# A mixture-of-experts block on eight cores: the last shared down stage summed in the banks of the last projection, its weights loaded earlier, result rows refilled singly, and weight casts spread differently

**Profiler page.** How to read it: one execution, slowest core, us unless ns; L and a number is a source line. 1 busy time by engine, 2 the same in 40 slices (tenths; PEclk the granted TensorE clock), 3 DMA queues, 4 the chain that set the end, 5 groups by cost and what they waited for, 6 DMA issues and landing times.

```text
span 2142.7 us, 30816 instructions; the slowest of 8 cores (2102.2 to 2142.7 us)
## 1 busy us (share of the span) xinstructions
PE 1839.1 (86%) x10408; PEld 925.0 (43%) x10408; DVE 546.4 (26%) x1242; ACT 847.0 (40%) x1458; POOL 572.7 (27%) x643
## 2 busy tenths in 40 slices
PE   5978898899996698998988989998899989891476
PEld 2544554446643344443444444444444434440132
DVE  0334444434357101200210021012002200211883
ACT  0434554105220353454444444553454445440035
POOL 2001100000020343443433433443344434310000
PEclk9989999899999899999999999999999999996799
DMA  9899998799853659689797995997877987879872
GB/s 152 155 178 126 121 122 108 119 121 124 129 107 71 123 124 177 147 177 206 156 223 164 195 195 124 215 214 149 169 186 170 202 179 171 161 162 230 277 246 118
DMA packets 97924, 347.88 MB, mean 162 GB/s; under 512 B 41576, under 2 KB 45032, under 8 KB 81008
## 3 DMA queue, kind: packets, MB, share of 16 engines
q0 software_dynamic: 83312, 292.26, 74.9%
q1 hardware_dynamic: 14464, 53.66, 7.5%
HBM read 972.08 MB, written 93.85 MB: 497 GB/s over the span
## 4 chain that ended last, share of the span: by engine, by line
PE 59%; DMA 29%; DVE 4%; issue 3%; ACT 2%; SPq 1%; POOL 1%; DVEq 0%; ACTq 0%; POOLq 0%
DMA w2s<-w,widx 14%; PE pB L628 14%; PE pA L606 11%; PE pC L526 7%; DMA wkh<-wk 7%; PE pC L512 7%; PE pA L453 5%; DMA yt<-yr 3%; PE pA L355 3%; DMA x0b<-xkv 2%; PE pA L495 2%; DVE ysum L1183 2%; PE pT L616 1%; PE pT L594 1%; DMA w1s<-w,widx 1%
## 5 line engine op out<-in xcount | busy, mean ns | idle before, releaser
L892 DVE TENSOR_TENSOR acc<-acc,pC 128x512 f32<-128x512 f32 x256 | 174.1, 687 | 1085.3 <-PE pC L526 965.1
L628 PE MATMUL pB<-w2s,hT 128*128 128x512 bf16 x1520 | 368.6, 399 | 76.6 <-DMA w2s<-w,widx 76.5
L606 PE MATMUL pA<-w1s,xT 128*128 128x512 bf16 x1520 | 349.2, 383 | 14.2 <-DMA w1s<-w,widx 12.1
L526 PE MATMUL pC<-ring,interb 128*128 128x512 bf16 x1024 | 249.9, 388 | 96.4 <-DVE acc L892 93.9
L628 PEld LDWEIGHTS pB<-w2s,hT 128*128 128x128 bf16 x1520 | 153.3, 102 | 279.6 <-issue 119.5
L827 ACT ACTIVATE ysb<-pB 128x512 f32<-128x512 f32 x190 | 113.5, 597 | 379.8 <-PE pB L628 378.1
L512 PE MATMUL pC<-x1b,ring 128*128 128x512 bf16 x1024 | 238.3, 380 | 0.1
L606 PEld LDWEIGHTS pA<-w1s,xT 128*128 128x128 bf16 x1520 | 149.6, 99 | 199.2 <-issue 24.6
L1269 POOL DMA_INDIRECT w2s<-w,widx x95 | 93.9, 988 | 443.9 <-ACT ysb L827 382.2
L815 ACT ACTIVATE pA<-pA 128x512 f32<-128x512 f32 x190 | 110.6, 582 | 190.9 <-PE pA L606 189.2
L526 PEld LDWEIGHTS pC<-ring,interb 128*128 128x128 bf16 x1024 | 96.1, 99 | 203.7 <-issue 116.8
(11 more groups left out here) (211 smaller groups left out, 1910.2 us busy)
## 6 DMA issues: line engine op xcount, KB each, us to landing
w1b<-w POOLq DMA_DIRECT2D x32, 1024.0 KB, 35.7
yt<-yr SPq DMA_DIRECT2D x64, 512.0 KB, 10.3
ring<-up POOLq DMA_DIRECT2D x32, 512.0 KB
ring<-dn POOLq DMA_DIRECT2D x32, 512.0 KB
wqh<-wq POOLq DMA_DIRECT2D x16, 512.0 KB, 18.4
acc<-xo SPq DMA_DIRECT2D x1, 8192.0 KB, 72.0
wop<-wo POOLq DMA_DIRECT2D x4, 2048.0 KB, 22.3
y<-acc SPq DMA_DIRECT2D x8, 1024.0 KB, 3.9
```

The source lines that it names most:

```text
L526: ins = t.matmul(pwin(b), interb[:, c * 1024 + tt * 128:c * 1024 + tt * 128 + 128], rg[:, c * 512:(c + 1) * 512], start=(c == 0), stop=(c ...
L606: ins = t.matmul(pwin(b), xT[l % 2][:, k * 128:(k + 1) * 128], w1s[c][:, k * 1024 + wi * 512:k * 1024 + wi * 512 + 512], start=(k == 0), s ...
L628: ins = t.matmul(pwin(b), hT[:, k * 128:(k + 1) * 128], w2s[c][:, k * 1024 + wi * 512:k * 1024 + wi * 512 + 512], start=(k == 0), stop=(k ...
L892: v.tensor_tensor(acc[:, o:o + 512], acc[:, o:o + 512], pwin(b), ALU.add).then_inc(done[b], 1)
```

**Starting point.**

| what | value |
|---|---|
| median of 3 timed runs | 2128.34 us (2121.72 to 2305.42) |
| profiled execution, slowest core | 2144.36 us, span 2142.7 us (cores 2102.2 to 2142.7) |
| granted TensorE clock, mean of cores | 0.939 to 0.952 |
| busy over the span: PE, ACT, DVE | 86%, 40%, 26% |
| 60 to 330 us (attention): PE busy, DMA share, moved | 230.45 of 270 us, 0.98, 140 GB/s |
| 360 to 380 us: DMA share | 0.26 |
| 420 to 440 us: DMA share | 0.48 |
| 460 to 480 us: DMA share, moved | 1.02, 126 GB/s |
| 580 to 600, 600 to 620 us: DMA share | 0.12, 0.24 |
| 1960 to 2000 us: PE busy, clock, DMA share | 0.00 us, 0.50, 0.96 |
| 2000 to 2143 us: PE, DVE busy, clock | 96.04, 97.08 us, 0.89 |
| casts `w1b`: size, issue to landing | 1024 KB, 35.7 us (24.8 to 89.8) |
| `fc1w`: size, issue to landing | 2048 KB, 42.5 and 66.1 us; second issued at 483.7, first fc1 matmul at 546.0 us |

**Reference program.**

```python
# attention, x: [1, 8192, 2048], 16 heads of 128
q = x @ Wq;  kv = x @ Wkv                       # kv: 512 wide
k = kv @ Wk;  v = kv @ Wv
mask = (ki <= qi) & ((qi - ki < 128) | (ki < 16))
attn = softmax(where(mask, q k^T / sqrt(128), min))
x = layernorm(x + (attn v) @ Wo)
# experts
scores = sigmoid(x @ gate_w.T); sb = scores + gate_bias
# 2 of 4 groups by the sum of their top 2, then 8 of 32 experts by sb
wsel = scores[topi] / sum * 2.5;  cw[t, topi] += wsel
x_lat = x @ fc1_w.T                             # 1024 wide
h = relu2(einsum('tl,eil->eti', x_lat, w1)) * cw.T[:, :, None]
y_lat = einsum('eti,eli->tl', h, w2)
routed = y_lat @ fc2_w.T
shared = relu2(x @ shared_up_w.T) @ shared_down_w.T   # 4096 wide
out = layernorm(x + shared + routed)
```

**Modification.** The last 8 down pieces leave the piece sequence (120 pieces instead of 128). For each of the 8 row sets TensorE starts the four banks of the last projection with the 16 down matmuls and goes on into the same banks with the 32 of `fc2`. The four last down weight tiles are in the three ring buffers and one more (`dnl`). `fc2w` goes to the two homes of `w1s` and is loaded during the last slots, instead of during the last pieces. The second set of `yt` goes to the home of `x1b`. Each `yt` tile is refilled when the combine step that read it has ended, instead of all eight when the set has been summed. There is one `ysum` and four `ybf`. VectorE combines sets 0 and 1, then alternates `last_add(tt)` and `combine(tt+2)`. Apart from that end: the casts issued by GpSimd in attention are one a head (14) instead of one and two by turns (21), and 2, 3, 4, 4 and 5 follow at five places in and before the `wo` stage instead of 4, 4 and 3 at three; the `xkv` input is laid out so that each load is contiguous in a partition; `wkv` is loaded in four parts instead of eight; and the queue of SyncE begins its later loads (with the 8 MB `acc`) after the second half of q of head 2 instead of head 0.

```diff
@@ -33,14 +33,15 @@
 NRING = 3
 NXS = 4
 PIECES0 = 17
-NPIECE = 128
+NPIECE = 120
+NYB = 4
 RT_CHO = 39
 
 
 def build_nc():
     nc = bass.Bass("TRN2", target_bir_lowering=False)
 
-    d_xkv = nc.dram_tensor("xkv", [D, TH], F32, kind="ExternalInput").ap()
+    d_xkv = nc.dram_tensor("xkv", [8, 128, 2 * TH], F32, kind="ExternalInput").ap()
     d_xo = nc.dram_tensor("xo", [T, D], F32, kind="ExternalInput").ap()
     d_mask = nc.dram_tensor("mask", [NQT, 128, 272], BF16, kind="ExternalInput").ap()
     d_ident = nc.dram_tensor("ident", [128, 128], BF16, kind="ExternalInput").ap()
@@ -145,15 +146,14 @@
             for i in range(NRING)]
     ysb = [sb(f"ysb{i}", [128, 1024], F32, AB + 136832 + 4096 * i) for i in range(2)]
 
-    fc2w = [sb(f"fc2w{i}", [128, 8192], BF16, AB + 79488 + 16384 * i) for i in range(2)]
-    yt = [[sb(f"yt{i}_{k}", [128, 1024], F32, AB + (46720, 0)[i] + 4096 * k)
+    dnl = ring + [sb("dnl3", [128, 2048], BF16, AB + 120448)]
+    fc2w = [sb(f"fc2w{i}", [128, 8192], BF16, AB + 16384 * i) for i in range(2)]
+    yt = [[sb(f"yt{i}_{k}", [128, 1024], F32, AB + (46720, 79488)[i] + 4096 * k)
            for k in range(TOPK)] for i in range(2)]
-    ysum = [sb(f"ysum{i}", [128, 1024], F32, AB + 136832 + 4096 * i) for i in range(2)]
-    ybf = [sb(f"ybf{i}", [128, 1024], BF16, AB + (112256 + 2048 * i if i < 6 else
-                                                  40960 + 2048 * (i - 6)))
-           for i in range(NQT)]
-    yTe = [sb(f"yTe{i}", [128, 1024], BF16, AB + 32768 + 2048 * i) for i in range(2)]
-    junk = sb("junk", [128, 2048], F32, AB + 128640)
+    ysum = sb("ysum", [128, 1024], F32, AB + 136832)
+    ybf = [sb(f"ybf{i}", [128, 1024], BF16, AB + 112256 + 2048 * i) for i in range(NYB)]
+    yTe = [sb(f"yTe{i}", [128, 1024], BF16, AB + 140928 + 2048 * i) for i in range(2)]
+    junk = sb("junk", [128, 2048], BF16, AB + 40960)
 
     pA = nc.alloc_psum_tensor("pA", [128, 1024], F32)
     pB = nc.alloc_psum_tensor("pB", [128, 1024], F32)
...
@@ -318,7 +319,8 @@
         for fc in range(DC):
             if fc % 2 == 0:
                 t.wait_ge(s_x0[fc // 2], 16)
-                t.wait_ge(s_wkv[fc // 2], 16)
+            if fc % 4 == 0:
+                t.wait_ge(s_wkv[fc // 4], 16)
             for i in range(8):
                 m, wi = i // 2, i % 2
                 ins = t.matmul(pwin(KVBANK[i]),
@@ -646,27 +648,38 @@
                 m2(NS - 1)
             piece(p, 1)
 
+        for pn in range(3):
+            u = 60 + pn
+            t.wait_ge(s_ring[u % NRING], 16 * (u // NRING + 1))
+        t.wait_ge(s_dnl, 16)
+        for i in range(8):
+            evicted(("up", 28 + i // 2, i % 2))
         for tt in range(NQT):
+            banks = ["pA.0", "pA.1", "pB.0", "pB.1"]
+            for pn in range(4):
+                take(banks[pn], ("fc2", tt, pn))
+                for c in range(4):
+                    t.matmul(pwin(banks[pn]),
+                             interb[:, c * 1024 + tt * 128:c * 1024 + tt * 128 + 128],
+                             dnl[pn][:, c * 512:(c + 1) * 512], start=(c == 0), stop=False)
             bt = ["pT1", "pT2"][tt % 2]
             take(bt, ("yT", tt))
             t.wait_ge(s_ybf, tt + 1)
             for k in range(MC):
                 ins = t.transpose(PT[bt][:, k * 128:(k + 1) * 128],
-                                  ybf[tt][:, k * 128:(k + 1) * 128], ident[:, :])
+                                  ybf[tt % NYB][:, k * 128:(k + 1) * 128], ident[:, :])
             ins.then_inc(full[bt], 1)
             evicted(("yT", tt))
             if tt == 0:
                 t.wait_ge(s_fc2[0], 16)
                 t.wait_ge(s_fc2[1], 16)
             for pn in range(4):
-                b = ["pA.0", "pA.1", "pB.0", "pB.1"][pn]
-                take(b, ("fc2", tt, pn))
                 for k in range(MC):
-                    ins = t.matmul(pwin(b), yTe[tt % 2][:, k * 128:(k + 1) * 128],
+                    ins = t.matmul(pwin(banks[pn]), yTe[tt % 2][:, k * 128:(k + 1) * 128],
                                    fc2w[k // 4][:, k % 4 * 2048 + pn * 512:
                                                 k % 4 * 2048 + pn * 512 + 512],
-                                   start=(k == 0), stop=(k == MC - 1))
-                ins.then_inc(full[b], 1)
+                                   start=False, stop=(k == MC - 1))
+                ins.then_inc(full[banks[pn]], 1)
 
     def scalar_prog(s):
         for m in range(LC):
@@ -1173,15 +1186,20 @@
             w = cwk[:, 8 * tt + k:8 * tt + k + 1]
             if k == 0:
                 v.wait_ge(s_yt[tt % 2], 128 * (tt // 2 + 1))
-                if tt >= 2:
-                    v.wait_ge(s_ybf, tt - 1)
-                v.tensor_scalar(ysum[tt % 2][:, :], yt[tt % 2][0][:, :], w, None, ALU.mult
+                if tt >= 1:
+                    v.wait_ge(s_ybf, tt)
+                v.tensor_scalar(ysum[:, :], yt[tt % 2][0][:, :], w, None, ALU.mult
                                 ).then_inc(s_sum, 1)
                 return
             v.wait_ge(s_sum, 7 * tt + k)
-            dst, sig = (ybf[tt], s_ybf) if k == TOPK - 1 else (ysum[tt % 2], s_sum)
-            v.scalar_tensor_tensor(dst[:, :], yt[tt % 2][k][:, :], w, ysum[tt % 2][:, :],
-                                   ALU.mult, ALU.add).then_inc(sig, 1)
+            if k < TOPK - 1:
+                v.scalar_tensor_tensor(ysum[:, :], yt[tt % 2][k][:, :], w, ysum[:, :],
+                                       ALU.mult, ALU.add).then_inc(s_sum, 1)
+                return
+            if tt >= NYB:
+                produced(v, ("yT", tt - NYB))
+            v.scalar_tensor_tensor(ybf[tt % NYB][:, :], yt[tt % 2][k][:, :], w, ysum[:, :],
+                                   ALU.mult, ALU.add).then_inc(s_ybf, 1)
 
         def last_add(tt):
             for pn in range(4):
@@ -1199,26 +1217,21 @@
             v.tensor_scalar(negm[:, tt:tt + 1], negm[:, tt:tt + 1], -1.0 / D, None, ALU.mult
                             ).then_inc(s_st, 1)
 
-        for tt in range(3):
+        for tt in range(2):
             for k in range(TOPK):
                 combine(tt, k)
-        for i in range(16):
-            dn_out(v, NPIECE - 8 + i // 2, i % 2)
-            combine(3 + i // 8, i % 8)
         for tt in range(NQT):
             last_add(tt)
-            if tt + 5 < NQT:
+            if tt + 2 < NQT:
                 for k in range(TOPK):
-                    combine(tt + 5, k)
+                    combine(tt + 2, k)
 
     def gpsimd_prog(g):
         for q in range(8):
-            g.dma_start(wkvb[:, q * 1024:(q + 1) * 1024],
-                        d_wkv[:, q * 1024:(q + 1) * 1024]).then_inc(s_wkv[q], 16)
-            g.dma_start(
-                x0b[:, q * 2 * TH:(q + 1) * 2 * TH].rearrange("p (m t) -> p m t", m=2),
-                d_xkv[q * 256:(q + 1) * 256, :].rearrange("(m p) t -> p m t", p=128)
-            ).then_inc(s_x0[q], 16)
+            if q % 2 == 0:
+                g.dma_start(wkvb[:, q * 1024:(q + 2) * 1024],
+                            d_wkv[:, q * 1024:(q + 2) * 1024]).then_inc(s_wkv[q // 2], 16)
+            g.dma_start(x0b[:, q * 2 * TH:(q + 1) * 2 * TH], d_xkv[q]).then_inc(s_x0[q], 16)
 
         def precast(e):
             g.dma_start(d_w1b[e * 128:(e + 1) * 128, :], d_w1[0][e * 128:(e + 1) * 128, :]
@@ -1238,14 +1251,20 @@
                 if pr >= 2:
                     produced(g, ("v", pr - 2, 4))
                 g.dma_start(wvp[pr % 2][:, :], d_wv[pr]).then_inc(s_wv[pr % 2], 16)
-            for _ in range(2 - h % 2 if h >= 2 else 0):
+            for _ in range(1 if h >= 2 else 0):
                 precast(ne)
                 ne += 1
         produced(g, ("q", NH - 1, 1))
         for i in range(2):
             g.dma_start(wop[i][:, :], d_wo[i]).then_inc(s_wo[i], 16)
+        for _ in range(2):
+            precast(ne)
+            ne += 1
         produced(g, ("av", NG // 4 - 1))
         g.dma_start(wop[2][:, :], d_wo[2]).then_inc(s_wo[2], 16)
+        for _ in range(3):
+            precast(ne)
+            ne += 1
         for i in range(3):
             if i == 0:
                 produced(g, ("wo", 0, 7))
@@ -1253,7 +1272,7 @@
             else:
                 produced(g, ("wo", i, 7))
                 g.dma_start(fc1w[i - 1][:, :], d_fc1[i - 1]).then_inc(s_fc1[i - 1], 16)
-            for _ in range(4):
+            for _ in range(4 + i // 2):
                 if ne < NE:
                     precast(ne)
                     ne += 1
@@ -1324,7 +1343,7 @@
         load_w2(1)
         for l in range(NS):
             p = PIECES0 + l - 1
-            if l >= 1 and p % 2 == 1 and (p + 5) // 2 < NPIECE // 2:
+            if l >= 1 and p % 2 == 1 and (p + 5) // 2 < 63:
                 piece_done(g, p)
                 load_unit((p + 5) // 2)
             if l + NXS < NS:
@@ -1338,21 +1357,23 @@
                     produced(g, ("m2", l - 1, 1))
                     load_w2(l + 1)
                 send(l - 1)
```

(28 more changed lines are left out.)

**Effect.** Run time went down by 0.73%.

The changed kernel takes 2114.15 us (median of 8 runs) against 2127.61 us, a ratio of 0.9927 with a 95% interval of 0.9905 to 0.995: about 15 us faster by the ratio, where 75 were forecast. In some executions four of the eight cores run slower; the ratios leave these executions out and the medians in us do not, so a ratio can differ a little from the quotient of two medians. The profiled execution of before took 2144.36 us, some 16 us above its median, so the two profiles stand 34 us apart and overstate the gain; stages are compared here by what changed from one mark to the next.

What follows compares the result with a forecast made beforehand. The prediction saw TensorE held up at the end, by VectorE and row loads, and in attention, by key weights behind casts. It summed 2128 - 58 (end) - 22 (attention) + 6 (weight wait) - 1 (opening) = 2053 us, range 2025 to 2088.

Steps and rivals of the forecast that it cites:

- the charge of 6 us: Behind attention: a wait for the second half of the latent (fc1) weights, caused by the moved casts, costs 6 us.
- 60 us of transfer into some 55 us of stretches with a low DMA share: Seven casts, 60 us of transfer, move behind attention, where stretches at low DMA share hold some 55.
- 22 gained in attention: Attention: one cast a head instead of one and a half frees about 4 us of queue per head; 22 us gained.
- 14 us a row set: End: VectorE sets the pace; combine steps with gaps 10.5 us, plus four last adds and statistics, 14 us a row set.
- 132 us from the first combine to the end: End: from 1945, eight row sets take 112 us, to 2057; last projection, norm and store add about 20, to 2077.
- 8 more for the halved clock after the idle stretch: End: an allowance of 8 us for the halved clock after the idle stretch, leaving 58 us gained.
- The 22 us of adds: End: summing the down product in PSUM removes 32 VectorE adds of 685 ns, 22 us.
- the wait of a down product behind three combines: End, before: the last down pieces wait 75.5 us for VectorE, which runs three combines ahead of the first down sum.
- row set 0 near 1945 us, about 5 us later than before: End: row set 0 comes near 1945 us, about 5 us later, as the last scatter queues behind 4 MB of weights.
- 58 for the end: End of the kernel: 2077 instead of 2143 us, less 8 us allowed for the clock: 58 us gained.
- 1 for the opening: Opening: the new layout gives 1 us.
- The way to slower that the forecast named: Moved casts surface ahead of latent and ring weights (+60), row loads stay 40 us a set: about 2185; slower by over 2% 0.02.

**Why the forecast of 2053 us was wrong.**

The kernel became 0.7% faster (ratio 0.9927, 0.9905 to 0.995), and 3.5% were forecast. A cast here is one of GpSimd's 32 conversions of half of `w1` to bf16 in DRAM. Split by the run that had the casts as before and all else of the change: the new end and opening are worth 1.9% (ratio 0.9807, 0.9785 to 0.983), about 41 us, and the new places of the casts cost about 26 us of that.

**The main cause: the seven moved casts were priced by the idle room of the old stage, and cost more than they gave.** The failed step is the charge of 6 us for a wait for the second half of the fc1 weights: that wait was 27.9 us, and one for the stores of fc1's outputs, which had no term, was 20.1. The forecast counted 60 us of transfer into some 55 us of stretches with a low DMA share, and set the 6 us against 22 gained in attention. Of the 55 us some 33 lay between 580 and 620 us, behind the fc1 weights, while five of the seven casts stand ahead of their second half in the queue. Attention did gain: the output projection started 30.5 us earlier, the wait for key weights fell from 29.5 to 8.3 us, and the granted clock there rose from 0.94 to 0.98. But the DMA share in attention fell from 1.01 to 0.84 (100 to 330 us), and that room cannot be used later, while behind attention the transfer engines were full for 234 us on end (shares 1.00, 1.01 and 0.98 from 366 to 600 us). The second half of the fc1 weights landed at 552.8 us (issued at 452.1, 100.7 us on the way); before it had landed at 549.8 (483.7 and 66.1). The same time, but TensorE now wanted it 30 us sooner and waited 27.9 us. Then the stores of fc1's outputs took up to 36.5 us and cost another 20.1 us. The clock fell with the waits, to 0.85 between 460 and 560 us and 0.77 between 560 and 600. From the start of the output projection to the end of fc1 the kernel took 53.1 us longer (267.9 against 214.8), of which attention had gained 30.5: fc1 ended 22.6 us later than before, and the first expert slot started 21.7 us later.

Three runs show that it is the amount and not the place. With the casts as before, the first slot was back at 713.7 us and the ratio was 0.9807. With the seven casts behind the fc1 weights, these came in time, but the stores took up to 53.3 us, the first slot started at 740.2 us, and the ratio was 0.994 (0.9918 to 0.9962), no better than the change. On the mean of eight cores of one job, the first slot started at 709.4 us with the casts as before, 734.6 with the casts as changed and 736.0 with them behind the weights. With the seven casts left out (their experts' gathers of that half skipped too, so only the part up to the first slot is read) both waits were all but gone (0 and 1.9 us) and the first slot started at 681.9 us on the mean of eight cores, 46 us earlier than with the change. What the first slot follows is the end of fc1: it starts 97 to 100 us behind it in all five kernels (slowest cores: 612.1 and 710.1 us before, 614.1 and 713.7 with the casts put back, 634.7 and 731.8 with the change, 640.7 and 740.2 with the casts behind the weights, 588.4 and 688.1 with seven left out). That points to the stalls of fc1, and not to the end of the last cast, as what delays it.

The Trainium skill, page DMA: Bandwidth & Descriptors, section Issuing engines are not separate DMA queues, says that transfers issued by ScalarE, SyncE and GpSimd run on the same 16 engines and interleave. The trace agrees: a store of 256 KB from SyncE's queue took 2.0 us at best, and 53.3 us while GpSimd's casts held the share at 0.97.

**The end: the pace was right, its start was not.** The forecast gave 14 us a row set by VectorE's steps; the chain shows 13.55. It gave 132 us from the first combine to the end (1945 to 2077), and 8 more for the halved clock after the idle stretch; the profile shows 130.6, against 196.4 before, so those 8 us were not needed (granted clock 0.83 from 1960 to 2020 us and 1.00 from 2020 on). The 22 us of adds and the wait of a down product behind three combines are gone. The step that failed here is "row set 0 near 1945 us, about 5 us later than before": on the mean of four cores the first combine came 54.5 us behind the last w2 matmul, against 35.3 before, so 19 us later (20 on the mean of all eight). The forecast saw that the last scatter queued behind 4 MB of weights, but took the delay for 5 us. On core 5 the scatter was issued at 1926.8 us and the first row load could go only at 1951.6, 24.8 us later, against 3.7 before; the eight row tiles then needed 26.5 us, against 30.2 before. So the scatter brought 21.1 us of delay, and the row loads gave 3.7 back. The base was misread too: before, the first combine started at 1946.3 us, and 5 us later would have been 1951 and not 1945.

That delay is not a matter of order either. With the weights issued behind the scatter, the scatter took 3.8 us and the rows were issued at once, but the first combine came 62.2 us behind the last w2 matmul and the ratio was 0.9946 (0.9925 to 0.9967), no gain; on top of the casts as before the same edit cost 8 us (2105.59 against 2097.29 us), and the first combine came 63.2 us behind the last w2 matmul instead of 55.1 (means of eight cores, one job). Rows and weights then share full engines, and set 0 is complete only when all eight tiles are. With half of those weights left out the gap was 41.6 us, 12.9 less than with the change. The weights took their time on the transfer engines in each of these places: before, they were issued at 1937.9 us, beside the loads of row set 1, for which VectorE waited 26.7 us; now they stand in front of set 0, whose wait grew from 40.0 to 60.2 us.

In sum, by the ratios: the end and the opening gained about 41 us instead of the 59 of the forecast (58 for the end, 1 for the opening); the casts cost about 26 us instead of gaining 16. 18 and 42 us make the 60 that were missed. The profiles of core 5 show half of the 18: from the last w2 matmul to the end of the span the kernel took 183.8 us, against 232.2 before and 174.5 by the forecast (1910.5 to 2077, and 8 for the clock). In these 9 us the first combine is 18.7 us later than forecast (53.2 us behind the last w2 matmul instead of 34.5), and the stretch behind it gave 9.4 back (130.6 instead of 140). The other half stays open. The opening was not measured alone; with the casts as before, which has the new opening too, the output projection started at 396.9 us on the mean of eight cores, against 397.3, so it gave 1 us at most by then. Also open is why 7 us of the delay are made up between the first slot (+21.7 us) and the last w2 matmul (+14.4 us) in the profiles of before and after; between two kernels of one job, casts as changed (and the last weights behind the scatter) and casts as before, nothing was made up: 25.2 us at the first slot, 29.1 at the last w2 matmul, means of eight cores.

The way to slower that the forecast named had the moved casts all surface in front of the fc1 and ring weights, at 60 us: that is the mechanism that was found, and close to its size (53.1 us from the output projection to the end of fc1). It was given only as an outer case, with row loads that stay slow, and had no place in the sum.

**What to carry over.**

Moving transfers out of a stage with a full DMA share makes that stage faster, but everything behind it is then wanted sooner; add the transfers of the stages up to the next point where all must be done, and see whether that sum or TensorE sets the time there. Idle room read in the old profile is lost when the stage in front of it shortens, and cannot be counted twice. Where the share was 1.0 on both sides, reordering the queue here only changed which wait shows: bytes left out made the next stage start sooner. A large load ahead of a small transfer that starts the next stage should be priced by its full time on the engines.

**What the runs showed of the hardware.**

- Bytes are a poor measure of a transfer's time here, and it depends on the kind. With the DMA share at 1.01 the mix of casts and converting weight loads moved 126 to 127 GB/s, as the profile counts it (460 to 560 us); with a share of 0.98 to 1.01 the loads of fp32 result rows moved 330 to 344 GB/s (2000 to 2060 us):

```profile
2000.00:2020.00 20.00, 15.05 (x64) 6.58 (x65) 18.21 (x32) 5.89 (x7) 0.00 (x0) 0.83 0.99 330
2020.00:2040.00 20.00, 16.75 (x89) 7.80 (x87) 18.47 (x24) 9.92 (x14) 0.00 (x0) 1.00 0.98 337
2040.00:2060.00 20.00, 16.77 (x83) 7.54 (x82) 18.57 (x30) 7.75 (x8) 0.00 (x0) 1.00 1.01 344
```

- In this stretch DVE is busy for 18.2 to 18.6 of 20 us and the transfer engines for all of it: the end runs close to two limits at once, and a faster VectorE alone would gain little there. That is read from the shares, not tried.
